# A transformer block on eight cores: order of the first loads, and the phase in which the next block is normed and transposed

### What does this kernel compute?

```python
# x: (2, 4096, 2048); 16 query heads, 8 key/value heads, head size 128
mod = (_silu(L0_c) @ L0_wmod).reshape(2, 6, 1, -1)
sa, ca, ga, sb, cb, gb = (mod[:, i] for i in range(6))
ga = (2 * (ga >= 0) - 1) * jnp.maximum(jnp.abs(ga), 0.25)    # gb too
h = _layernorm(x) * (1 + ca) + sa
x = x + ga * attention(h, wq, wk, wv, wo)    # softmax(q k^T / sqrt(128)) v, then @ wo.T
h = _layernorm(x) * (1 + cb) + sb
x = x + gb * moe(h)  # top 2 of 8 experts (2048x2048), silu, projection, residual, RMS norm
```

### Which lines change?

It changes the order of loads and of the work on the next block. The vectors `cvec` and `norm_w` and the router's weights are laid out on the host so that each partition reads one run; `norm_w`, `router_b` and `router_w` are loaded after the K/V stage. The first four `wmod` tiles are issued ahead of GpSimd's memsets. `xin` 4 waits for `wk`, and `xin` 8 for `wv`. Block 0 is transposed after all 32 `wmod` tiles and modulated as it is evicted; block 1 is normed and transposed in block 0's V phase (pieces in fours behind groups 12 to 15). From block 1 on, the next block is normed during the K groups and transposed during the V groups, two pieces behind each of groups 8 to 15.

```diff
@@ SyncE
-            sp.dma_start(out=cfm[:, :], in_=bass.AP(cvec, 0, [[1, 128], [128, DC]]),
-                         allow_slow_non_contiguous=True).then_inc(s_c, 16)
-            sp.dma_start(out=nwfm[:, :], in_=bass.AP(norm_w, 0, [[1, 128], [128, DC]]),
-                         allow_slow_non_contiguous=True).then_inc(s_nw, 16)
-            sp.dma_start(out=rb_b[:, :, :],
-                         in_=bass.AP(router_b, 0, [[0, 128], [0, 8], [1, E]])).then_inc(s_rb, 16)
+            sp.dma_start(out=cfm[:, :], in_=cvec[:, :]).then_inc(s_c, 16)
             for tc in range(NTC):
+                if tc == 4:
+
+                    sp.wait_ge(s_wk, 64)
                 if tc == 8:
 
-                    sp.wait_ge(s_wk, 64)
+                    sp.wait_ge(s_wv, 64)
...
             sp.wait_ge(s_u, NTC)
+            sp.dma_start(out=nwfm[:, :], in_=norm_w[:, :]).then_inc(s_nw, 16)
+            sp.dma_start(out=rb_b[:, :, :],
+                         in_=bass.AP(router_b, 0, [[0, 128], [0, 8], [1, E]])).then_inc(s_rb, 16)
@@ GpSimd
+            for n in range(4):
+                load_shift_scale(n)
             g.memset(ident[:, :], 0.0).then_inc(s_g, 1)
...
-            g.dma_start(out=rwb[:, :, :], in_=bass.AP(router_w, 0, [[8, 128], [1024, DC], [1, 8]]),
-                        allow_slow_non_contiguous=True).then_inc(s_rw, 16)
-            for n in range(32):
-                if n >= 4:
-                    g.wait_ge(s_wmm, n - 3)
...
+            for n in range(4, 32):
+                g.wait_ge(s_wmm, n - 3)
+                load_shift_scale(n)
...
             g.wait_ge(s_kg, 64)
+            g.dma_start(out=rwb[:, :, :], in_=router_w[:, :, :]).then_inc(s_rw, 16)
@@ TensorE
+    def turned(b, j):
+
+        if b == 0:
+            return (4 * max(0, j - 12), 4 * max(0, j - 11))
+        return (2 * max(0, j - 8), 2 * max(0, j - 7))
...
-                if n in (11, 23):
-                    for dc in range(DC):
-                        block_transposes(n // 12, dc)
+            for dc in range(DC):
+                block_transposes(0, dc)
...
-                    if j == 0 and b >= 2:
+                    if j == 0:
                         pe.wait_ge(s_ha, 8 * (b + 1))
                         pe.wait_ge(s_hv, 8 * (b + 1))
...
                     if 2 <= j <= 9:
                         k_norms(8 * b + j - 2)
-                        if 1 <= b < NB - 1:
-                            block_transposes(b + 1, 2 * (j - 2))
-                            block_transposes(b + 1, 2 * (j - 2) + 1)
+                    if b < NB - 1:
+                        for dc in range(*turned(b, j)):
+                            block_transposes(b + 1, dc)
@@ VectorE
             for b in range(NB):
...
+                for j in range(8):
+                    n = 8 * b + j
+                    v.wait_ge(s_kvev, 16 * b + j + 1)
+                    if n >= 4:
+                        v.wait_ge(s_kn, n - 3)
+                    v.tensor_mul(ksq[:, n % 4, :], kst[:, n % 4, :], kst[:, n % 4, :]).then_inc(s_ksq, 1)
+                    if 1 <= b < NB - 1:
+
+                        if j % 2 == 1:
+                            first_stats(4 * (b + 1) + j // 2)
+                        elif j > 0:
+                            first_norm(4 * (b + 1) + j // 2 - 1)
+                if b == 0:
+                    first_norm_block(1)
+                elif b < NB - 1:
+                    first_norm(4 * (b + 1) + 3)
+                if b < NB - 1:
+                    for dc in range(1, DC, 2):
+                        modulate_turned(b + 1, dc)
@@ ScalarE, behind the eviction of group j
-                    if j in (11, 12, 13, 15) and b < NB - 2:
-                        first_std(4 * b + 8 + (11, 12, 13, 15).index(j))
+                    if b < NB - 1:
+                        if b == 0 and 8 <= j < 12:
+                            first_std(j - 4)
+                        if b > 0 and 2 <= j <= 8 and j % 2 == 0:
+                            first_std(4 * (b + 1) + j // 2 - 1)
+                        lo, hi = turned(b, j)
+                        for dc in range(lo, hi, 2):
+                            modulate_turned(b + 1, dc)
```

More of the change, by code:

```diff
@@ L63, in build_program @@
     wo_h = nc.dram_tensor("wo_h", [128, DC, D], F32, kind="ExternalInput")
-    router_w = nc.dram_tensor("router_w", [D, E], F32, kind="ExternalInput")
+    router_w = nc.dram_tensor("router_w", [128, DC, E], F32, kind="ExternalInput")
     router_b = nc.dram_tensor("router_b", [1, E], F32, kind="ExternalInput")
@@ L69, in build_program @@
     proj_b = nc.dram_tensor("proj_b", [1, D], F32, kind="ExternalInput")
-    norm_w = nc.dram_tensor("norm_w", [1, D], F32, kind="ExternalInput")
-    cvec = nc.dram_tensor("cvec", [1, D], F32, kind="ExternalInput")
+    norm_w = nc.dram_tensor("norm_w", [128, DC], F32, kind="ExternalInput")
+    cvec = nc.dram_tensor("cvec", [128, DC], F32, kind="ExternalInput")
     wmod = nc.dram_tensor("wmod", [D, 6 * D], F32, kind="ExternalInput")
@@ L224, in w_slot, with h_block @@
         return (n * E + e) % RING
+    def h_block(b):
+        return hown[:, b, :, :] if b < 2 else hring[:, b % 2, :, :]
+    def turned(b, j):
+        if b == 0:
+            return (4 * max(0, j - 12), 4 * max(0, j - 11))
+        return (2 * max(0, j - 8), 2 * max(0, j - 7))
     def last_bank(t, i):
@@ L245, in build_program @@
         s_hv = sem("s_hv")
-        s_hm = sem("s_hm")
         s_wk = sem("s_wk")
@@ L477, in _, with load_shift_scale @@
         def _(g):
+            def load_shift_scale(n):
+                g.dma_start(out=wm_bf[:, n % 4, :],
+                            in_=bass.AP(wmod, (n % DC) * 128 * (6 * D) + (1 - n // DC) * D,
+                                        [[6 * D, 128], [1, D]])).then_inc(s_wm[n % 4], 16)
+            for n in range(4):
+                load_shift_scale(n)
             g.memset(ident[:, :], 0.0).then_inc(s_g, 1)
@@ L496, in _ @@
                 g.memset(ridx[:, :, e:e + 1], float(E - e)).then_inc(s_init, 1)
-            g.dma_start(out=rwb[:, :, :], in_=bass.AP(router_w, 0, [[8, 128], [1024, DC], [1, 8]]),
-                        allow_slow_non_contiguous=True).then_inc(s_rw, 16)
-            for n in range(32):
-                if n >= 4:
-                    g.wait_ge(s_wmm, n - 3)
-                g.dma_start(out=wm_bf[:, n % 4, :],
-                            in_=bass.AP(wmod, (n % DC) * 128 * (6 * D) + (1 - n // DC) * D,
-                                        [[6 * D, 128], [1, D]])).then_inc(s_wm[n % 4], 16)
+            for n in range(4, 32):
+                g.wait_ge(s_wmm, n - 3)
+                load_shift_scale(n)
             for i in range(4):
@@ L801, in _ @@
                 ins.then_inc(s_wmm, 1)
-                if n in (11, 23):
-                    for dc in range(DC):
-                        block_transposes(n // 12, dc)
+            for dc in range(DC):
+                block_transposes(0, dc)
             for b in range(NB):
-                ht = hown[:, b, :, :] if b < 2 else hring[:, b % 2, :, :]
+                ht = h_block(b)
                 for j in range(16):
                     n = 16 * b + j
-                    if j == 0 and b >= 2:
+                    if j == 0:
                         pe.wait_ge(s_ha, 8 * (b + 1))
@@ L819, in _ @@
                         for dc in range(DC):
-                            if j == 0 and b < 2:
-                                pe.wait_ge(s_hm, DC * b + dc + 1)
                             ins = pe.matmul(PS[:, n % 4, :], wk[:, dc, j * 128:(j + 1) * 128], ht[:, dc, :],
@@ L1177, in output_rows, with modulate_turned @@
                 v.tensor_add(eri[:, :], pv[:, 0, :], pv[:, 1, :]).then_inc(s_er, 1)
+            def modulate_turned(b, dc):
+                v.wait_ge(s_tp, DC * b + dc + 1)
+                v.tensor_scalar(h_block(b)[:, dc, :], P[1][:, :], modfm[:, 1, dc:dc + 1],
+                                modfm[:, 0, dc:dc + 1], ALU.mult, ALU.add).then_inc(s_hv, 1)
             v.wait_ge(s_init, 20)
[L1180 to L1184, removed]
+            first_norm_block(0)
             v.wait_ge(s_wmm, 32)
@@ L1188, in _ @@
             v.wait_ge(s_mod, 1)
[L1189 to L1194, removed]
-            for b in range(NB):
[L1197 to L1210, removed]
+            for dc in range(1, DC, 2):
+                modulate_turned(0, dc)
+            for b in range(NB):
+                for j in range(8):
[14 more added lines that the diff above has]
+                if b < NB - 1:
+                    for dc in range(1, DC, 2):
+                        modulate_turned(b + 1, dc)
             v.wait_ge(s_kn, 64)
@@ L1395, in first_std, with modulate_turned @@
                              bias=consts[:, 0:1]).then_inc(s_std1, 1)
[L1397 to L1402, removed]
+            def modulate_turned(b, dc):
+                a.wait_ge(s_tp, DC * b + dc + 1)
+                a.activation(h_block(b)[:, dc, :], P[0][:, :], AF.Identity,
```

(12 more changed lines are left out.)

### Where does the old version spend its time?

The page is one execution under the profiler, slowest core; times in us unless marked ns, Lnnn a source line. Parts: engine busy times, 40 slices in busy tenths (PEclk is TensorE's granted clock), DMA queues, the critical chain, the costliest instruction groups (busy, mean ns, idle before and its releaser), DMA issues.

```text
span 2160.2 us, 46542 instructions; the slowest of 8 cores (2115.4 to 2160.2 us)
## 1 busy us (share of the span) xinstructions
PE 1796.5 (83%) x17557; PEld 1195.5 (55%) x17557; DVE 928.1 (43%) x1710; ACT 942.8 (44%) x1554; POOL 194.2 (9%) x380
## 2 busy tenths in 40 slices
PE   0225799989999899999999999982688988887796
PEld 0222344444444566666666665442588888877343
DVE  0622344424411455655552213777744334333465
ACT  0100122222221799898899895334922222221232
POOL 1120000000000100000000000012212111110220
PEclk9999999999999999999999999995789999999898
DMA  7899877767642755664668994558869999888744
GB/s 137 187 160 196 163 158 161 149 166 172 124 113 59 250 184 198 220 222 158 240 204 307 284 158 135 176 191 221 237 132 191 201 196 196 171 169 239 254 176 156
DMA packets 143002, 400.14 MB, mean 185 GB/s; under 512 B 37296, under 2 KB 77488, under 8 KB 120624
## 3 DMA queue, kind: packets, MB, share of 16 engines
q0 software_dynamic: 41728, 158.91, 39.9%
q1 hardware_dynamic: 81088, 204.42, 28.8%
q10 hardware_dynamic: 19968, 33.82, 4.6%
HBM read 422.56 MB, written 117.19 MB: 250 GB/s over the span
## 4 chain that ended last, share of the span: by engine, by line
PE 67%; DMA 20%; DVE 5%; issue 3%; ACT 3%; POOL 1%; SPq 1%; another core or an unknown queue 0%; ACTq 0%; DVEq 0%; POOLq 0%
PE p L703 10%; PE ps L693 10%; PE ps L830 10%; DMA eo<-eos 10%; PE ps L822 9%; PE ps L776 9%; PE p L668 5%; PE ps L924 4%; DMA xin<-xb 4%; PE ps L975 3%; PE p L975 3%; DMA wk<-wk_t 2%; PE p L648 1%; DMA wm_bf<-wmod 1%; PE p L636 1%
## 5 line engine op out<-in xcount | busy, mean ns | idle before, releaser
L1453 ACT ACTIVATE pt<-ps,bias_g 128x1024 bf16<-128x1024 f32 x512 | 552.4, 1113 | 56.3 <-PE ps L693 52.9
L703 PEld LDWEIGHTS p<-vg,pt 128*128 128x128 bf16 x4096 | 271.7, 98 | 131.1 <-issue 24.8
L703 PE MATMUL p<-vg,pt 128*128 128x129 bf16 x4096 | 317.6, 220 | 9.7 <-DVE avs L1061 5.1
L693 PE MATMUL ps<-qu,kg 128*128 128x512 bf16 x1024 | 305.5, 380 | 7.8 <-ACT pt L1453 4.6
L776 PE MATMUL ps<-wc,xt 128*128 128x128 bf16 x3840 | 244.0, 224 | 48.4 <-ACT eos L1508 25.5
L1340 DVE COPY wc<-wr 128x2048 bf16 x240 | 163.8, 694 | 246.3 <-PE ps L779 224.6
L776 PEld LDWEIGHTS ps<-wc,xt 128*128 128x128 bf16 x3840 | 233.8, 100 | 53.3 <-issue 53.1
L1508 ACT ACTIVATE eos<-ps 128x128 bf16<-128x128 f32 x368 | 98.9, 279 | 319.9 <-PE ps L779 245.8
L822 PE MATMUL ps<-hring,wk 128*128 128x512 bf16 x768 | 173.4, 382 | 0.0
L830 PE MATMUL ps<-wv,hring 128*128 128x512 bf16 x768 | 169.2, 379 | 0.0
L668 PE MATMUL p<-hown,wq 128*128 128x512 bf16 x512 | 164.1, 379 | 1.8 <-DVE qmx L1036 1.8
(11 more groups left out here) (235 smaller groups left out, 1956.0 us busy)
## 6 DMA issues: line engine op xcount, KB each, us to landing
wmf<-wmod SPq DMA_DIRECT2D x64, 1024.0 KB, 5.9
wr<-expert_w POOLq DMA_DIRECT2D x96, 512.0 KB, 15.2
xin<-xb SPq DMA_DIRECT2D x32, 1024.0 KB, 10.8
xs<-zero SPq DMA_DIRECT2D x8, 4096.0 KB, 37.3
wm_bf<-wmod POOLq DMA_DIRECT2D x32, 512.0 KB, 16.1
wbs<-expert_w POOLq DMA_DIRECT2D x32, 512.0 KB, 7.8
wr<-wbs POOLq DMA_DIRECT2D x32, 512.0 KB, 13.2
eo<-eos SPq DMA_DIRECT2D x40, 256.0 KB, 17.7
```

The source lines that it names most:

```text
L693: ins = pe.matmul(PS[:, u % 2 * 2 + i, :], kgs[gg % 2][:, kc * 128:(kc + 1) * 128], qu[:, n % 8, :], start=True, stop=True)
L703: ins = pe.matmul(P[qs // 2][:, qs % 2 * 129:qs % 2 * 129 + 129], pt[:, u % 3, i * 512 + qs * 128:i * 512 + (qs + 1) * 128], vgs[gg % 2][: ...
L1453: a.activation(pt[:, u % 3, :], PS[:, u % 2 * 2:(u % 2 + 1) * 2, :], AF.Exp, bias=bias_g[:, gg % 2:gg % 2 + 1], scale=float(1.0 / np.sqrt( ...
```

### How fast was the old version?

| | |
|---|---|
| time, median of 3 runs | 2156.11 us (2154.59 to 2168.85) |
| profiled execution, its own time | 2161.83 us |
| span of its slowest core (5) | 2160.2 us |
| spans of the eight cores | 2115.4 to 2160.2 us |
| PE busy | 1796.5 us (83%) |
| DVE, ACT, POOL busy | 928.1, 942.8, 194.2 us |
| chain that ended last | PE 67%, DMA 20%, DVE 5% |
| first K matmul with `wk` | 184.16 us |
| wait of the first V group for `wv` | 8.0 us |
| DMA share from 0 to 60, 60 to 146, 146 to 184 us | 0.80, 0.85, 1.06 |
| PE busy from 0 to 60, 60 to 146, 146 to 184 us | 5.09, 26.90, 2.26 us |

### What happened to the run time?

The kernel with the change took 2186.46 us (median of 18 runs, 2170.27 to 2278.66), the kernel before 2164.85 us on the same occasions. The span of the slowest core in the profiled execution is 2197.1 us (core 4).

What follows compares the result with a forecast made beforehand. The prediction took loads as the limit until about 184 us, then TensorE at 60.1 us a block. Its terms, -34 + 19 + 26 - 9 = +2, led it to take 2155 us, range 2130 to 2176.

Steps and rivals of the forecast that it cites:

- The start: Before the first K matmul: loads without the ring's stops bring it to about 150 us, 34 us earlier.
- Block 0: First K/V block: TensorE stops behind group 12 for late xin 7; about 67 to 86 us, +19.
- Blocks 1 to 6: Later K/V blocks: TensorE waits at two places in each, six times 4.3 us, +26.
- the wait for the last normed tile: V phase of blocks 1 to 6: deviation sits behind V's first eviction, TensorE waits about 3 us for u.
- the last transposed piece at the block's end: End of blocks 1 to 6: last two transposes modulated after V's last group, nothing to overlap, 1.3 us.
- The clock: Block 0 only: a lower clock, with the burst transposes, adds to TensorE's stop; no size of its own.
- one old stop of 8 us: Block 4: the existing stop of 8 us for a K store may stay.
- The credit for block 1: Block 1: the 8.7 us stop for late tiles goes, entered as -9 in the sum.
- The way to slower that I named: Start and block ends: loads run no faster alone, start gains 18 us only, block-end waits stay; 2176 us.

### Why was the prediction wrong?

The forecast was 2155 us, no change, in a range up to 2176; measured were 2186 us and a ratio of 1.0112. Part of the gap in microseconds is the reference: the kernel before has a median of 2164.85 us over 18 runs, 9 above the three runs the forecast stood on. As a difference the forecast was about -1 us and the result +24.

**The main cause.** TensorE now waits inside every block of the K/V stage but the last. A block, 512 rows, is 8 groups of K matmuls (the K phase) and 8 of V (the V phase); the next block is normed in the K phase and must be transposed from the first V group on. Blocks 1 to 6 together take 407.1 us instead of 366.2, +40.9; block 0 takes 83.1 instead of 68.2, +14.9; the start is 34.9 us earlier, which leaves the stage 20.8 us longer. It is shown by taking parts alone. With only the new order inside the blocks the kernel took 1.0149 of before (1.0073 to 1.0225), and blocks 1 to 6 took 31 us more on the four cores compared, where the whole change adds 39. With only the small loads it took 0.9936. With the whole change but the transposes begun two V groups later the ratio fell from 1.0112 to 1.0031 (0.9998 to 1.0065).

**The start, mechanism right, the number in part luck.** I worked out the first K matmul at 150 us from 3.1 us for each tile of `wmod`, the modulation weights, with its ring of four slots never standing still, 34 us ahead of the slowest core's 184.2. The ring turned in 12.2 us for four tiles, 3.05 us each, and K started at 144.1 us. That is 40 us ahead of 184.2; the 34.9 us are counted from the mean of the cores before, 179.0, so the forecast of 34 agrees with them only because the two starting points differ. Nor did the trace before give the 3.1: sixteen tiles from 97 to 150 us are 3.3 us each, with which the same sum gives 158 us. The small loads, with four tiles issued first, are worth 13 us by themselves.

**Block 0, direction right, 4 us too large.** I forecast 67 to 86 us, since the last x tile of block 1 (xin 7) can't be loaded before its first tile is normed. It went from 68.2 to 83.1: the load took 7.9 us, not the 19.8 of a load in the trace before. The forecast also had a slip in it: 46, 19.8 and 5 us put the end of TensorE's stop at 71 us after the start of K, not at 67. The repair didn't help. With block 1 normed and transposed as in later blocks, block 0 stayed at 82.6 us: its V phase shrank by 4.6 us and the wait for `wv` grew from 9.2 to 13.3. So the order was not its only limit; that xin 7, loaded earlier, delays `wv` is likely and wasn't shown apart.

**Blocks 1 to 6, the step that failed.** I put 4.3 us on each block (3 for the wait for the last normed tile, 1.3 for the last transposed piece at the block's end) and took back 8.7 us for a stop in block 1: +17 in all. Measured: +40.9. The two waits were there, and in blocks 2, 3 and 6, where nothing else is in the way, they had the forecast size (3.0 and 1.3 us on the mean of the cores). Three other terms were wrong.

- The clock. Behind most of these waits TensorE was granted 1.2 instead of 2.4 GHz for part of a group. In block 3 of the slowest core that was 0.59 on the mean of 6 us, and a V group of 5.93 us instead of 3.45; the six such groups of that core took 3.45 to 5.96 us, 1.6 more than 3.45 on the mean. I named the clock for block 0 and left it out of six other blocks. The undisturbed blocks 2, 3 and 6 grew by 6.2 us on the mean, not 4.3. With the transposes begun two groups later the wait for the normed tile and the slow group went from these blocks, waits of 2.2 us for ScalarE's evictions came, and they took 63.6 us instead of 65.9 (59.7 before). On the page "TensorE: Matmul & The Clock Gate", under "What's actually happening", the Trainium skill states that the throttled state is the default and activity releases it. The trace agrees: a granted clock of 0.69 while TensorE was busy 0.94 of 3 us, 0.59 in the 6 us behind that, and then 1.00.
- Stores of K. The norm in the K phase brings the loads of x there, and the four slots for K tiles then run out: ScalarE waited 18.4 us for stores on core 4, and 11.6 to 29.4 us on the eight cores. Block 4 grew by 13.5 us, where I had kept one old stop of 8 us and priced nothing new. With eight slots no core waited for a store and block 4 gave back 5.3 us; a late x tile became the next limit.
- The credit for block 1. The 8.7 us stop was read from one core, the slowest, where block 1 stood 6.7 us above an undisturbed block (66.3 against 59.6). Over the eight cores it took 64.1 us, 4.5 above an undisturbed block, and in the change it took 67.4, still 1.5 above. So 3.0 us came back.

Put together: the sum had +2 where the stage has +20.8. Some 24 us are missing in blocks 1 to 6: 11 in the 6.2 us a block, 7 more in block 4, and 6 in the credit. About 4 too many stand in block 0. The way to slower that I named was a start that gains 18 us only (it adds up to 2174 us, not to the 2176 I gave). The start gained more than that, and the loss lay in the blocks.

**Left open.** 8 of the 39 us by which blocks 1 to 6 grew on cores 4 to 7 came only with the whole change and not with the new order alone. With the later transposes the stage ends at 684.2 us, 1.9 behind the kernel before, yet the mean of the spans is 12.3 us longer (2146.8 against 2134.5 in the same comparison). Its attention takes 621.1 us a core instead of 617.2, its experts 469.8 instead of 459.0 (with the change as it is, 620.8 and about 462). With the change all cores reach the first K matmul within 2 us of each other (143.3 to 144.9), before they were spread from 171.2 to 187.5. The kernel with only the new order (170 to 190 us) has 617.5 us of attention, the one with only the small loads (162 to 169 us) 617.2. Whether cores in step disturb each other later was not tried. Nor is it known why block 4 is the slowest of blocks 1 to 6 in every kernel with the new order (68 to 75 us).

### What carries over to other kernels?

When a producer (norm) and its consumer (transposes) move into neighbouring phases, look at the last tile: write out when its last input arrives, which engine does its small steps behind which eviction, and what the consumer does meanwhile. Two groups of slack were worth 0.8% here. Price such a wait with the slower clock behind it, in every block where it falls, and when loads move into another phase, count what else in that phase waits on a DMA. Read a stall to be credited from all cores, not from the slowest one.

### What did the runs show of the hardware?

A 128 KB store of a K tile depends on its company far more than on its size. The two views are of the change, core 4, by issues (size, median us to landing). The first is block 7 with no x left to load (648 to 668 us), the second the K phase of block 3 and the start of its V phase (380 to 398 us):

```profile
ks<-kst ACTq DMA_DIRECT2D x6, 128.0 KB, 2.0
```

```profile
xin<-xb SPq DMA_DIRECT2D x3, 1024.0 KB, 20.7
wbs<-expert_w POOLq DMA_DIRECT2D x2, 512.0 KB, 11.1
pbs<-proj_w POOLq DMA_DIRECT2D x1, 1024.0 KB, 21.8
ks<-kst ACTq DMA_DIRECT2D x5, 128.0 KB, 23.4
```

2.0 us with next to nothing beside it, 23.4 beside three loads of x and the conversions of weights, although it is on a queue of its own. The conversions alone don't do it here: in block 6 (568 to 634 us), with five conversions of 512 KB and two of 1024 KB but one load of x, eight such stores took 2.6 us in the median.

A wait of some 3 us can cost TensorE almost as much again in the group after it. Behind the waits of blocks 1 to 6 on core 4 the group of 3.45 us took up to 2.5 us more, 1.6 on the mean and nothing in one of the six.
